# Windowed attention: the product with V in 32-row pieces, from one transpose of the probabilities and a copy of V shifted by one window

**Profile.** One profiled execution on the slowest core, in us unless ns is written; L12 is line 12 of the kernel. 1 busy time (PEld: TensorE's weight loads), 2 busy tenths in 40 slices (PEclk: granted clock), 3 DMA queues, 4 the chain that ended last, 5 costly groups with the idle time before them and its releaser, 6 DMA issues.

```text
span 2427.3 us, 63228 instructions
## 1 busy us (share of the span) xinstructions
PE 1907.1 (79%) x24548; PEld 1443.9 (59%) x24548; DVE 1971.3 (81%) x2593; ACT 1269.8 (52%) x2991; POOL 1299.6 (54%) x1803
## 2 busy tenths in 40 slices
PE   5658788877888887787896887796778887788787
PEld 4446666646666645666654666664666664666664
DVE  3469999669999758999848999947999956999963
ACT  2235656445565536555634556543665644555652
POOL 3256666256666346666536666516666626666630
PEclk8768889898898888888898989888888989898989
DMA  2000000100000000000010000010000010000000
GB/s 75 18 1 1 0 0 0 38 10 2 0 0 0 29 18 2 0 0 0 1 38 11 1 0 0 1 38 10 1 0 0 0 38 10 1 0 0 0 1 18
DMA packets 29647, 21.98 MB, mean 9 GB/s; under 512 B 13034, under 2 KB 26216, under 8 KB 29416
## 3 DMA queue, kind: packets, MB, share of 16 engines
q1 hardware_dynamic: 29544, 20.41, 2.9%
HBM read 19.36 MB, written 1.05 MB: 8 GB/s over the span
## 4 chain that ended last, share of the span: by engine, by line
DVE 37%; PE 29%; issue 15%; ACT 12%; DVEq 1%; POOL 0%; ACTq 0%; POOLq 0%
PE ps L841 26%; DVE rotB L667 6%; DVE nrm L672 6%; ACT prob L447 6%; DVE nsq L679 5%; DVE mx L715 5%; ACT sq L415 4%; PE ps L844 4%; DVE PT L705 3%; DVE PTp L709 3%; ACT V L432 2%; DVE PT L707 2%; DVE xs L653 1%; DVE ssum L687 1%; DVE rotA L663 1%
## 5 line engine op out<-in xcount | busy, mean ns | idle before, releaser
L447 ACT ACTIVATE prob<-ps,mxn,rq 128x64 f32<-128x64 f32 x1536 | 481.8, 453 | 536.0 <-DVE mxn L719 536.0
L279 POOL TENSOR_TENSOR rotA<-rotA,rotB 128x1024 f32<-128x1024 f32 x192 | 457.0, 2380 | 296.4 <-DVE rotB L667 295.9
L844 PE MATMUL ps<-mats,rotA 128*128 128x128 f32 x1552 | 283.1, 329 | 330.5 <-ACT V L432 324.7
L844 PEld LDWEIGHTS ps<-mats,rotA 128*128 128x128 f32 x1552 | 230.3, 173 | 380.2 <-ACT V L432 344.5
L841 PE MATMUL ps<-w_hi,x_hl 128*128 128x512 f32 x768 | 343.7, 491 | 74.5 <-DVE rotB L667 50.8
L663 DVE TENSOR_TENSOR rotA<-ps,rot_tab 128x1024 f32<-128x1024 f32 x192 | 233.6, 1217 | 110.3 <-ACT sq L415 101.9
L303 POOL TENSOR_TENSOR prob<-prob,rsum 128x1024 f32<-128x1024 f32 x96 | 182.8, 1904 | 261.5 <-DVE rsum L689 261.5
L415 ACT ACTIVATE sq<-ps 128x1024 f32<-128x1024 f32 x192 | 199.8, 1040 | 221.8 <-PE ps L841 221.7
L841 PE MATMUL ps<-PT,V 128*64 128x128 f32 x3072 | 271.0, 331 | 23.2 <-DVE PT L707 23.1
L705 DVE STREAM_TRANSPOSE PT<-prob 32x512 f32<-32x512 f32 x384 | 269.3, 701 | 17.8 <-POOL prob L303 12.1
L841 PEld LDWEIGHTS ps<-w_hi,x_hl 128*128 128x128 f32 x768 | 176.6, 230 | 137.5 <-DVE rotB L667 56.5
(11 more groups left out here) (132 smaller groups left out, 3285.3 us busy)
## 6 DMA issues: line engine op xcount, KB each, us to landing
rotB<-in_L_ffn_Wqkv SPq DMA_DIRECT2D x12, 512.0 KB, 4.5
sq<-in_L_ffn_Wqkv SPq DMA_DIRECT2D x6, 512.0 KB, 5.2
wo<-in_L_ffn_Wo SPq DMA_DIRECT2D x6, 512.0 KB, 3.7
w<-in_L_ffn_W SPq DMA_DIRECT2D x6, 341.0 KB
rot_tab<-in_L_attn_x SPq DMA_DIRECT2D x4, 256.0 KB, 4.3
rot_base<-in_c_rot SPq DMA_DIRECT2D x1, 1024.0 KB, 6.9
out<-rot_tab SPq DMA_DIRECT2D x4, 256.0 KB, 2.5
w<-in_L_ffn_W SPq DMA_DIRECT2D x6, 114.0 KB
```

The source lines that it names most:

```text
L279: gp.tensor_tensor(rotA[:, p, h, :], rotA[:, p, h, :], rotB[:, h, :], ALU.add).then_inc(add_done[h], 1)
L447: ins = ac.activation(prob[:, p, i, :], ps[:, 4 + e, a * 64:a * 64 + 64], ACT.Exp, bias=mxn[:, i:i + 1], scale=rq[:, p, hh, ae:ae + 1])
L844: return te.matmul(o, i, ident, start=True, stop=True, is_transpose=True)
```

**Old kernel.**

| | before |
|---|---|
| median of 3 runs | 2424.91 us (2421.62 to 2430.88) |
| span of the profiled execution | 2427.3 us |
| busy share PE, DVE, ACT, POOL | 79%, 81%, 52%, 54% |
| busy in 1400 to 1500 us (steady tiles) of PE, DVE, ACT, POOL | 80.9, 95.1, 60.1, 61.8 us |
| chain that ended last, by engine | DVE 37%, PE 29%, issue 15%, ACT 12% |
| from one batch of exponentials to the next (1134.82, 1154.87 us) | 20.05 us |
| transposes on the chain at one layer's end, 1209.03 to 1224.86 us | 14 of 0.70 to 0.72 us |

**Reference program.**

```python
# q, k: normalised, scaled, rotated; x is (2, 1024, 128), DEPTH = 6, WINDOW = 32
bk2, bv2 = look(bk), look(bv)          # previous window and own window: 64 keys
sim = einsum('bhwie,bhwje->bhwij', bq, bk2) * 8.0
attn = softmax(where(mask, -max, sim), -1)
out = einsum('bhwij,bhwje->bhwie', attn, bv2)   # the product with V
x = out.reshape(b, n, 1024) @ Wo + x
```

**Patch.** The probabilities of a tile are transposed by one instruction over all 128 rows, in 32x32 blocks. `Vs` holds V shifted down by one window, filled by two SBUF-to-SBUF transfers per tile. Each head and window is then two products of 32 rows, one with `Vs` (window before), one with `V` (own window). Halves of the product are now pairs of windows and not groups of heads, and each half writes both output banks. The loops over layers and tiles are written out.

```diff
-        PT = sb("PT", [P, 2, HEADS, P])
-        PTp = sb("PTp", [P, 2, HEADS, 2 * WIN])
+        Vs = sb("Vs", [P, 2, INNER])
+        PT = sb("PT", [P, 2, HEADS, 2, WIN])
...
+            def shift_values(l, t, p):
+                sp.wait_ge(v_evac[0], l * TILES + t + 2)
+                sp.wait_ge(v_evac[1], l * TILES + t + 2)
+                sp.wait_ge(av_done[1], l * TILES + t + 1)
+                sp.wait_ge(vs_done, (l * TILES + t) * 32 + 1)
+                sp.dma_start(Vs[WIN:P, p, :], V[0:P - WIN, p, :]).then_inc(vs_done, 16)
+                sp.dma_start(Vs[0:WIN, 1 - p, :], V[P - WIN:P, p, :]).then_inc(vs_done, 16)
...
             def evac_v(l, t, p, h):
                 act.wait_ge(v_done[h], l * TILES + t + 2)
-                act.wait_ge(av_done[1], l * TILES + t + 1)
+                if not (isinstance(t, int) and t == 0):
+                    act.wait_ge(av_done[1], l * TILES + t)
+                    act.wait_ge(vs_done, (l * TILES + t - 1) * 32 + 1)
...
             def evac_o(l, t, h):
-                act.wait_ge(av_done[h], l * TILES + t + 2)
+                act.wait_ge(av_done[1], l * TILES + t + 2)
...
-                with act.Fori(0, TILES // 2 - 2) as j:
+                for j in range(TILES // 2 - 2):
...
-            def spread(l, t, p, windows=range(NW)):
...
-                for w in windows:
-                    q0 = WIN * w
-                    ve.transpose(PT[q0:q0 + WIN, p, :, q0:q0 + WIN], prob[q0:q0 + WIN, p, :, WIN:])
-                    if w:
-                        last = ve.transpose(PT[q0 - WIN:q0, p, :, q0:q0 + WIN], prob[q0:q0 + WIN, p, :, 0:WIN])
-                    else:
-                        last = ve.transpose(PTp[P - WIN:P, p, :, 0:WIN], prob[0:WIN, p, :, 0:WIN])
+            def flip(l, t, p):
...
+                ve.transpose(PT[:, p].rearrange("p h j q -> p (h j q)"),
+                             prob[:, p].rearrange("p h k -> p (h k)")).then_inc(pt_done, 1)
...
                 if av:
-                    spread(l, s - 2, p, range(0, 1))
+                    flip(l, s - 2, p)
                 if score:
                     maxima(l, s - 1, 1 - p)
-                if av:
-                    spread(l, s - 2, p, range(1, NW))
...
             def av(l, t, p, h):
                 if h == 0:
                     pe.wait_ge(v_evac[1], l * TILES + t + 2)
+                    pe.wait_ge(vs_done, (l * TILES + t) * 32 + 33)
                     pe.wait_ge(pt_done, l * TILES + t + 2)
-                for i in range(4):
-                    for e in range(2):
-                        a = 4 * h + i
-                        o = (2 * a + e) * HD
-                        mm(ps[64 * e:64 * e + 64, O_BANK[h], i * P:(i + 1) * P], V[:, p, o:o + HD],
-                           PT[:, p, e * PAIRS + a, :], start=(i == 0), skip_group_check=True)
...
-                        ins = mm(ps[64 * e:64 * e + 64, O_BANK[h], i * P:i * P + 2 * WIN], V[P - WIN:P, 1 - p, o:o + HD],
-                                 PTp[P - WIN:P, p, e * PAIRS + a, :], start=False, skip_group_check=True)
+                    pe.wait_ge(o_evac[1], l * TILES + t + 1)
+                    if not (isinstance(t, int) and t >= TILES - 2):
+                        pe.wait_ge(tq_evac[0], l * TILES + t + 4)
+                else:
+                    pe.wait_ge(av_done[0], l * TILES + t + 2)
+                for a in range(PAIRS):
+                    for j, values in ((0, Vs), (1, V)):
+                        for e in range(2):
+                            for x in range(2):
+                                w = 2 * h + x
+                                o = (2 * a + e) * HD
+                                ins = mm(ps[64 * e:64 * e + 64, O_BANK[x], h * 256 + a * WIN:h * 256 + a * WIN + WIN],
+                                         values[WIN * w:WIN * w + WIN, p, o:o + HD],
+                                         PT[WIN * w:WIN * w + WIN, p, e * PAIRS + a, j, :],
+                                         start=(h == 0 and a == 0 and j == 0), skip_group_check=True)
```

More of the change, by code:

```diff
@@ L42 @@
 TQ_BANK, TK_BANK, V_BANK, O_BANK, Y_BANK = (2, 3), (3, 6), (7, 3), (7, 2), 6
+NW2 = NW // 2
 def tcol(t):
@@ L158, in program @@
         s_wattn, s_wffn = sem("s_wattn"), sem("s_wffn")
+        vs_done = cnt("vs_done")
         s_init = sem("s_init")
@@ L210, in _, with attention_weights @@
             sp.dma_start(bkv[:, 1, :], bv.partition_broadcast(P)).then_inc(s_bias, 16)
-            with sp.Fori(0, DEPTH) as l:
+            def attention_weights(l):
                 sp.wait_ge(v_done[1], l * TILES + 1)
@@ L226, in _, with ffn_weights @@
                 sp.dma_start(wo[:], Wo6[bass.ds(l, 1), :, :].rearrange("a (k p) n -> (a p) k n", p=P)).then_inc(s_wattn, 16)
+            def ffn_weights(l):
                 sp.wait_ge(xout_done, l * CHUNKS + 1)
@@ L239, in _, with layer @@
                     sp.dma_start(dst[:], src[bass.ds(l, 1), :].rearrange("a (p q) -> (a p) q", q=1)).then_inc(s_wffn, 16)
+            def shift_values(l, t, p):
[5 more added lines that the diff above has]
+                sp.dma_start(Vs[0:WIN, 1 - p, :], V[P - WIN:P, p, :]).then_inc(vs_done, 16)
+            def layer(l, more):
+                ffn_weights(l)
+                for j in range(TILES // 2):
+                    for p in range(2):
+                        shift_values(l, 2 * j + p, p)
+                if more:
+                    attention_weights(l + 1)
+            attention_weights(0)
+            for l in range(DEPTH - 1):
+                layer(l, True)
+            layer(DEPTH - 1, False)
             outr = out.rearrange("b (c i p) f -> (b c) p i f", i=4, p=P)
@@ L254, in _ @@
             gp.memset(one_half[:], 1.5)
-            gp.memset(PTp[:], 0.0)
-            gp.memset(PT[:], 0.0).then_inc(init_p, 1)
+            gp.memset(Vs[:], 0.0).then_inc(init_p, 1)
             gp.memset(kT[:], 0.0).then_inc(init_p, 1)
@@ L341, in layer @@
                 slot(l, 1, 1, True, False)
-                with pool.Fori(0, TILES // 2 - 2) as j:
+                for j in range(TILES // 2 - 2):
                     for p in range(2):
@@ L367, in _ @@
             slot(0, 0, 0, True, False)
-            with pool.Fori(0, DEPTH - 1) as l:
+            for l in range(DEPTH - 1):
                 layer(l, True)
@@ L430, in evac_v @@
                 act.wait_ge(v_done[h], l * TILES + t + 2)
-                act.wait_ge(av_done[1], l * TILES + t + 1)
+                if not (isinstance(t, int) and t == 0):
+                    act.wait_ge(av_done[1], l * TILES + t)
+                    act.wait_ge(vs_done, (l * TILES + t - 1) * 32 + 1)
                 ac.activation(V[:, p, h * HALF:(h + 1) * HALF], ps[:, V_BANK[h], :], ACT.Copy).then_inc(v_evac[h], 1)
             def evac_o(l, t, h):
-                act.wait_ge(av_done[h], l * TILES + t + 2)
+                act.wait_ge(av_done[1], l * TILES + t + 2)
                 act.wait_ge(y_done, l * TILES + t + 1)
-                ac.activation(oT[:, 4 * h:4 * h + 4, :], ps[:, O_BANK[h], :].rearrange("p (a n) -> p a n", a=4),
+                ac.activation(oT[:].rearrange("p a (w x n) -> p w x a n", w=NW2, x=2)[:, :, h],
+                              ps[:, O_BANK[h], :].rearrange("p (w a n) -> p w a n", w=NW2, a=PAIRS),
                               ACT.Copy).then_inc(o_evac[h], 1)
@@ L544, in _ @@
             slot(0, 0, 0, False, False, False)
-            with act.Fori(0, DEPTH - 1) as l:
+            for l in range(DEPTH - 1):
                 layer(l, True)
@@ L694, in build_xs @@
                 shift(xs[:, p, :], xin, tcol(t), P).then_inc(xs_done, 1)
-            def spread(l, t, p, windows=range(NW)):
[L699 to L702, removed]
-                for w in windows:
-                    q0 = WIN * w
-                    ve.transpose(PT[q0:q0 + WIN, p, :, q0:q0 + WIN], prob[q0:q0 + WIN, p, :, WIN:])
-                    if w:
-                        last = ve.transpose(PT[q0 - WIN:q0, p, :, q0:q0 + WIN], prob[q0:q0 + WIN, p, :, 0:WIN])
-                    else:
-                        last = ve.transpose(PTp[P - WIN:P, p, :, 0:WIN], prob[0:WIN, p, :, 0:WIN])
-                if NW - 1 in windows:
-                    last.then_inc(pt_done, 1)
+            def flip(l, t, p):
+                dve.wait_ge(norm_done, l * TILES + t + 2)
+                if not (isinstance(t, int) and t == 0):
+                    dve.wait_ge(av_done[1], l * TILES + t)
+                ve.transpose(PT[:, p].rearrange("p h j q -> p (h j q)"),
+                             prob[:, p].rearrange("p h k -> p (h k)")).then_inc(pt_done, 1)
             def maxima(l, t, p):
@@ L766, in layer @@
                 slot(l, 3, 1, True, True, True, False, True)
-                with dve.Fori(0, TILES // 2 - 3) as j:
+                for j in range(TILES // 2 - 3):
                     for p in range(2):
@@ L781, in layer @@
                 shift_chunk(l, 1)
-                spread(l, TILES - 1, 1)
```

(11 more changed lines are left out.)

**Forecast.** A ring through ScalarE, TensorE and VectorE, not VectorE's load, was taken to set each tile. To 2425 us, 3.4 us on 13 tiles in 6 layers added 265 and layer ends gave back 30: 2660 us, range 2560 to 2760.

**Outcome.** Slower: a run takes 18.1% more time than it did.

The changed kernel takes 2866.09 us (median of 4 runs, 2858.77 to 2871.58) against 2427.11 us before (4 runs): 1.1813 times, 95% interval 1.1786 to 1.184. It is slower, as forecast, but by 439 us where 235 were forecast, and 2866 lies outside the range of 2560 to 2760.

The account below looks back on a forecast made before the run.

Parts of the forecast that it names:

- the one ring of instructions that sets every tile: Steady tiles: a cycle of waits through ScalarE, TensorE and VectorE repeats every 20.05 us and sets the time per tile.
- this wait: Before the product's first half: waiting for q's eviction and V's shifted copy, start 4.6 us after V instead of 0.6.
- six of the eight transposes filled idle time: VectorE in a steady tile: only two transposes, 1.4 us, precede the maxima; one 1.4 us flip replaces them, gaining nothing.
- VectorE's load had set the tile: Rival for steady tiles: copies hidden, 4.2 us leave each of 78 tiles, about 2100 us; chance of faster 0.06.
- the layer ends: End of each layer: transposes stand on the chain of waits there, so 5 us per layer come back, 30 us.
- the size of the product on the ring: TensorE, first half of the product with V: 128 small matmul records take 1.8 us, against 2.4 before.
- the written-out loops: Loops over layers and tiles: unrolling counted as nothing, since the chain shows no gap at the loop ends.

**Why the direction was right and the size wrong.**

**The main cause of the 439 us is a new wait on the one ring of instructions that sets every tile.** The first half of the product with V may now start only when a shifted copy of V has landed, 4.11 us after V's eviction instead of 0.81. The old kernel with nothing changed but its loops written out takes 2401 us. With that copy and its wait alone put in, it took 2769 us: 368 of the 465 us that lie between 2401 and 2866. The prediction named this wait and read its length rather too long: it forecast 4.6 us against 0.6 before, 4.0 us more, and 3.3 more were measured. It had taken the landing time of a load of 512 KB, 4.5 us; the copies landed in 3.5.

**VectorE was busy, but in most tiles not the limit.** The prediction said that six of the eight transposes filled idle time, so that 4.2 us less work would give little. That held in the main: VectorE's busy time fell by 462 us (1971.3 to 1509.7) and the kernel got slower. The single transpose by itself, in the old kernel, saved 91 us, of 403 us if VectorE's load had set the tile (96 x 4.2). Of these the layer ends, which the prediction put at 5 us each, gave 6.6; the 0.75 us per tile on the ring it had at zero. In the old kernel VectorE did hold up the tile where TensorE was fast: in the 16 of 60 tiles at a granted clock of 1.00 its rotation began 1.4 to 1.5 us after the squares. In the other 44, and in all 60 of the changed kernel, it began within 0.05 us of them.

**Step that failed: the size of the product on the ring.** The prediction gave 1.8 us to the first half of the new product, 128 small records, and 2.4 to the old one, a gain of 0.6 us. It took 1.8 from the scores, whose 128 records run at a granted clock of 1.00. The product stands where TensorE comes out of a wait. In the tile read there the clock was 0.50 and the small records took 3.6 us; as many of them at 1.00 took 2.0. In the mean of 60 tiles (3 to 12 of the six layers) they took 3.30 us, against 2.41 for the old product: 0.9 us lost where 0.6 were to be gained. At equal clock the new half is the longer one, too: 2.0 us against 1.7 at 1.00, and 3.6 against 3.0 at 0.50. The gain forecast came from setting a row at 1.00 against one at 0.64, the 2.35 us from 1159.87 on in the old kernel. The projection behind it, which the prediction left unchanged, went from 2.50 to 2.97 us.

That this is the clock shows in the old kernel: product and projection took 3.4 to 3.5 us in its 16 tiles at 1.00 and up to 6.0 at 0.50, 4.91 in the mean. With only the copies and their wait added no tile was left above 0.52, and they took 5.92 us though not one matmul had changed. In the changed kernel they take 6.27.

So a tile lost 4.3 us (19.60 to 23.90): 3.3 of wait and 1.36 of slower TensorE work, less 0.4 elsewhere. Forecast were 3.4, as 4.0 of wait less 0.6; that the wait was taken 0.7 us too long hid half of the error on the product, which was luck. Counted over 13 tiles of a layer the loss is 59 us per layer (23.77 against 19.21 us per tile), 356 us in all against 265 forecast. The Trainium skill, "TensorE: Matmul & The Clock Gate", section "HAM oscillation — how this bites in real kernels", tells of waits for transfers between short pieces of work, after each of which TensorE starts on the low clock. This case's traces agree: 0.50, and 5.92 us for the work behind the wait.

**Step that failed: the ends of the layers.** The prediction gave back 30 us there, for transposes that leave the chain. They did leave it, but the copy's wait stands there too: at the end shown below it is 4.08 us of the chain. The rest of a layer outside its tiles went from 88.3 to 99.5 us, and its first two tiles from 38.7 to 42.5 us: 56 us over five such stretches and 23 over six, 79 us lost where 30 were to be gained. By runs, of the 85.6 us with loops written out the single transpose takes 6.6 away; the waits and later evictions that the new halves of the product bring add 6.6; with old products the copies add 7.6, and the small products on top of them 6.3: 99.5. One such end, of the changed kernel (its last two tiles):

```profile
1415.57 1.12 ACT L457 ACTIVATE V<-ps 128x512 f32<-128x512 f32 x2
...
1416.75 0.52 SPq L249 DMA_DIRECT2D Vs<-V  x1
...
1424.34 1.78 PEld L856 LDWEIGHTS ps<-mats,ln_sqb 128*128 128x128 f32 x8
...
1440.63 0.31 PE L856 MATMUL ps<-PT,V 32*64 32x32 f32 x5
1445.04 0.42 PE L856 MATMUL ps<-PT,V 32*64 32x32 f32 x3 [4.10 <-issue]
```

From V at 1416.69 the product waits to 1420.78, and the layer norm of the next part stands behind it in TensorE's order and starts at 1424.35. The last row is a gap of 4.10 us within one run of 128 records, where no instruction has a wait: 3 of them come 4 us late. The chain runs through it ("issue" is time in which the engine waited for nothing that the profile shows):

```profile
1416.70 4.08 issue
1420.78 9.05 PE ps L856 x233
...
1438.89 2.05 PE ps L856 x125
1440.95 4.10 issue
```

Such a gap, of 1.9 to 4.1 us, stands in the product of the last tile in five of the six layers, 15.9 us together. Over the whole kernel TensorE's idle time with no releaser is 94.7 us against 29.2 before. Of it 32 us are the copy's wait again, in 12 places ahead of a product, as at 1420.78 above: each product starts 0.09 us after the copy has landed.

Another 62 us are 65 gaps inside runs of the small products and of the scores. These gaps go with the small products: with them and without the copies they come to 63 us; with the old products, and loops written out, to at most 2.4, the copies there or not. They also go with the fetch of instructions, which grew from 1.44 MB to 5.57 (3.21 with the old products): each of the 65 ends 1.2 to 1.6 us after one of the trace's 340 instruction packets of 16 KB had ended. The one at 1440.95 to 1445.04 does so 1.26 us after. So the gaps end with the arrival of instructions; that the fetch alone makes them no run isolates. What they cost in all stays open too: most stand in the scores, and from squares to maxima a tile takes no longer than with the old products (8.93 us against 9.29).

**The loops were not quite nothing.** The prediction counted the written-out loops as nothing, since the chain showed no gap at the loop ends. Between layers the chain of the kernel before has 1.16 us of "issue" at 1284.84 and 2.11 us at 1665.72, each ahead of TensorE's first matmul after an idle time of 3.6 and 4.5 us. With loops written out alone the kernel gained some 20 us.

**The two waits stand behind each other.** Since each half of the product now writes both output banks, its start also waits for the eviction of q; with that wait alone it starts 3.39 us after V's eviction. Without the copies the changed kernel took 2804 us, a gain of only 62; without copies and with the old products 2629 us, still 228 over 2401. So the copy is enough to cause the loss, but taking it away doesn't cure it.

**What the small products cost** is small while the wait stands: 54 us (2812 with the old products, 2866 with the new). Without the copies it is 176 us.

**What stays open:** why the single transpose, worth 91 us alone, gives nothing with the wait in place (2769 with the wait and eight transposes, 2812 with the wait, one transpose, and output evictions that come after the second half). A part fits the traces: 0.41 of its 0.75 us per tile came with tiles at clock 1.00, and behind the copy's wait there are none in either kernel. The late evictions were not tried by themselves, nor were the transfers without the wait on them.

**What to carry to other kernels.**

Before you take work from the busiest engine, follow the ring that closes from tile to tile and ask what stands on it; a transfer put there, between an eviction and its next reader, made the reader 3.3 us later on every tile. Price work that starts right after a wait by rows that stand behind a wait, in several tiles and with their granted clock, and not by a row from the middle of a busy stretch; and add what the longer wait does to the work behind it. When one buffer wait is removed, look for the next one just behind it (here 0.7 us), which bounds what the removal is worth. Idle time that is put down to nothing need not be one thing: here a third of 94.7 us was the wait for the copy, and two thirds ended just after instructions had arrived.

**What the runs showed of the hardware that I had not expected.**

A copy of 384 KB and one of 128 KB within SBUF landed 3.5 and 3.4 us after their issue (medians of 96 each). The second is issued about 0.6 us behind the first, so they overlap, and no run has either of them alone. By the fit in the Trainium skill, "DMA: Bandwidth & Descriptors", section "Anatomy of one DMA — SWDGE (gpsimd) path", 2.0 us and bytes over 436,000 per us, an estimate is 2.9 and 2.3 us; that fit is for transfers issued by another engine, and the measured ones stand.

A VectorE operation on 32 elements per row took from 0.18 to 2.37 us in the changed kernel. In all 49 places where it took over 0.4 us it ended 0.04 us after a GpSimd addition (1579.39 and 1579.35 us here):

```profile
1576.98 2.37 POOL L302 TENSOR_TENSOR rotA<-rotA,rotB 128x1024 f32<-128x1024 f32 x1
```

```profile
1577.27 2.12 DVE L705 TENSOR_SCALAR nsq<-nrm 128x32 f32<-128x32 f32 x1
```

In the kernel before it is so in 95 of 96 places, 134 us of VectorE's busy time. That the two exclude each other is likely but not shown, since no run isolates it; the small one stands on the ring.
